# Pair interactions of a recommendation tower: 25 of 39 steps turned to pairs on the partitions, their sums over d done by TensorE

### Which function is being tuned?

```python
e = jnp.stack([tbl_0[ids[:, 0]], ..., tbl_31[ids[:, 31]]], axis=1)
idx_i, idx_j = np.triu_indices(32, k=1)
left = jnp.einsum('bpd,pde->bpe', e[:, idx_i, :], W)
z = jnp.sum(left * e[:, idx_j, :], axis=-1)
h = jnp.concatenate([z, dense_ctx], axis=1)
h = jnp.maximum(h @ W_top1 + b_top1, 0.0)
h = jnp.maximum(h @ W_top2 + b_top2, 0.0)
y = h @ W_top3
```

### Which lines change?

In 25 of the 39 steps (24 steps' worth of 16 pairs, 384 of the 496 pairs) the operands of the pair product are swapped. W is now the stationary operand, 64 rows by 128 columns, which are two pairs, and the turned fields move, 128 samples as columns. A full step is 8 matmuls of 128 columns instead of 2 of 512, and its result has two pairs on the partitions and the batch on the free axis. VectorE multiplies as before, now by the turned fields. The sum over d is done by TensorE: a 128x32 window of a matrix of zeros and ones is the stationary operand and 128 columns of products move, so that two pairs are added into two rows of one 32-row quadrant of an accumulator in PSUM. 16 of these per quadrant and tile, 192 in all, give 3 of the 4 tiles of z already turned. They are issued for two steps at a time, three steps after the later one. The rows of W_top1 are loaded in the new order of features by 89 transfers in place of one. The 14 other steps keep the old layout; ScalarE sums all their pairs, except in one full step, where it sums 4 of each 8 and VectorE the rest. GpSimd's folds are gone. The extra matmuls that only fill TensorE stay in fewer steps, and one tile of z is turned in place of four.

```diff
+Z_LAG = 4
+QUADS, QUAD = 4, 32
+TILE_PIECES = PART // 2
+ADD_LAG = RING
 W_FIRST, W_CHUNK = (6,), 8
-TURN_BANKS = 2
-GATHER_BOUND = 8
-FILL_BLOCKS = range(6, 11)
-TURN_AHEAD = 2
-Z_LAG = 6
+EARLY_TURNS = 6
+GATHER_BOUND = 9
+FILL_BLOCKS = range(8, 11)
+TURN_AHEAD = 1
+COPY_AHEAD = 2
 PICKS = [f for pair in PICK_PAIRS for f in pair]
...
+        self.act = 0 if column else min(ROW_ACT, count) if count == BANK_PAIRS and not self.near else count
...
     fields = [2 * m + 1 for m in sorted(blocks)]
-    return Step(number, block, None, len(fields), [(0, 0, f - 1, f, 1) for f in fields], 1, fields)
+    return Step(number, block, None, len(fields), [(0, 0, f - 1, f, 1) for f in fields], 1, fields, False)
+def by_columns(block, number, count):
+    if count < BANK_PAIRS:
...
     assert len(halves[0]) == len(halves[1]) == PAIRS // 2
...
+    features += range(PAIRS, FEATURES)
+    columns = [step.number for step in steps if step.column]
+    groups = [tuple(columns[n:n + 2]) for n in range(0, len(columns), 2)]
+    pieces, filled = [], [0, 0]
+    for group in groups:
+        first = 0 if filled[0] <= filled[1] else 1
+        those = []
+        for s, side in zip(group, (first, 1 - first)):
+            for n in range(steps[s].count // 2):
+                those += [Piece(s, bank, n, 2 * side + bank, *divmod(filled[side] + n, QUAD // 2)) for bank in range(2)]
+            filled[side] += steps[s].count // 2
+        pieces += sorted(those, key=lambda p: (p.tile, p.q, p.quad))
+    assert len(pieces) % TILE_PIECES == 0 and filled[0] == filled[1] and len(features) % PART == 0
+    assert all(a.tile <= b.tile for a, b in zip(pieces, pieces[1:]))
+    return halves, steps, features, pieces, groups
+HALVES, STEPS, FEATURES_OF_Z, PIECES, GROUPS_OF_TWO = plan()
 HALF_PAIRS = PAIRS // 2
 NSTEPS = len(STEPS)
-FOLDS = [s for s, step in enumerate(STEPS) if step.fold]
-DVE_SUMS = [s for s, step in enumerate(STEPS) if step.act < step.count]
+ROW_STEPS = [s for s, step in enumerate(STEPS) if not step.column]
+COLUMN_STEPS = [s for s, step in enumerate(STEPS) if step.column]
+DVE_SUMS = [s for s in ROW_STEPS if STEPS[s].act < STEPS[s].count]
+ZT = len(PIECES) // TILE_PIECES
+LAST_PIECES = [PIECES[TILE_PIECES * (k + 1) - 1] for k in range(ZT)]
+ADDED_GROUPS = [g for g in GROUPS_OF_TWO if not any(p.step in g for p in LAST_PIECES)]
+ZK = len(FEATURES_OF_Z) // PART
+assert ZT + ZK == KT
...
+def w1_loads():
+    loads = []
+    for s, step in enumerate(STEPS):
+        for bank in range(step.banks):
+            rows = step.pairs_of_bank(bank)
+            if step.column:
+                p = next(p for p in PIECES if p.step == s and p.bank == bank)
+                loads.append((ZK + p.tile, QUAD * p.quad + 2 * p.q, step.count, rows[0]))
+                continue
+            at = step.base + bank * step.count
+            for k in range(step.count):
+                tile, part = divmod(at + k, PART)
+                if k and not step.near and part:
+                    loads[-1] = loads[-1][:2] + (loads[-1][2] + 1, loads[-1][3])
+                else:
+                    loads.append((tile, part, 1, rows[k]))
+    loads.append((ZK - 1, PART - DENSE, DENSE, PAIRS))
+    assert sum(n for _, _, n, _ in loads) == FEATURES
+    return loads
+W1_LOADS = w1_loads()
...
 def fill_columns(s):
     step = STEPS[s]
-    if s == 0 or step.near:
+    if s == 0 or step.near and step.block == MOVED_BLOCK:
         return 384
-    few = step.count <= BANK_PAIRS // 2 and step.block < min(FILL_BLOCKS) + 2
-    return 256 if few or step.block in FILL_BLOCKS and s == first_step(step.block) else 0
-def last_step_of_tile(k):
...
+        z = sb("z", [PART, PART * ZK])
         zT = sb("zT", [PART, KT, ROWS])
+        adder = sb("adder", [PART, 2 * QUAD - 2])
         h1T = sb("h1T", [PART, O1, ROWS])
         h2T = sb("h2T", [PART, O2, ROWS])
         w1 = sb("w1", [PART, KT, HID1])
...
         ends = left[:, :, :, :, :].rearrange("p r h n e -> p r h (n e)")[:, :, :, 0:ROWS]
         h1_acc = [ends[:, (NSTEPS + o // 2) % RING, o % 2, :] for o in range(O1)]
         h2_slot = (NSTEPS + 2) % RING
         h2_acc = ends[:, h2_slot, :, :]
-        y_bank = TILE_USE[0] % TURN_BANKS
-        y_acc = turned[0:1, 1 - y_bank, 0, :]
+        zt_acc = turned[:, 1, :, :]
+        y_acc = turned[0:1, 0, 0, :]
...
@@ -273,7 +381,8 @@
                     load_tables(range(PICKED - LATE_TABLES, PICKED))
                 cols = slice(DIM * first, DIM * end)
                 sp.dma_start(w[:, cols], W[:, cols]).then_inc(w_in[n], 16)
-            sp.dma_start(w1[:, :, :], W_top1.rearrange("(k p) n -> p k n", p=PART)).then_inc(w1_in, 16)
+            for tile, part, count, row in W1_LOADS:
+                sp.dma_start(w1[part:part + count, tile, :], W_top1[row:row + count, :]).then_inc(w1_in, 16)
             sp.dma_start(w2[:, :, :], W_top2.rearrange("(k p) n -> p k n", p=PART)).then_inc(w2_in, 16)
             sp.wait_ge(y_ready, 1)
             sp.dma_start(y.rearrange("b a -> a b"), y_sb[:, :]).then_inc(y_out, 16)
...
                 ).then_inc(fields_in[f // 2], 16)
-            for s in FOLDS:
-                pool.wait_ge(prod_ready, s + 1)
-                terms = prod[:, s % PROD_RING, :, STEPS[s].act:STEPS[s].count, :]
-                for n, width in enumerate(FOLD_WIDTHS):
-                    if n:
-                        pool.wait_ge(halved, FOLDS.index(s) + 1)
-                    fold = nc.gpsimd.tensor_tensor(terms[:, :, :, 0:width], terms[:, :, :, 0:width],
-                                                   terms[:, :, :, width:2 * width], ALU.add)
-                    fold.then_inc(folded if width == FOLD_WIDTHS[-1] else halved, 1)
         @block.tensor
         def _(pe):
             def free_bank(u):
-                if u >= TURN_BANKS:
-                    pe.wait_ge(turned_copied, u - TURN_BANKS + 1)
+                if freed_by(u) is not None:
+                    pe.wait_ge(turned_copied, freed_by(u) + 1)
...
+            def add_group(group):
+                pe.wait_ge(prod_ready, group[-1] + 1)
+                pe.wait_ge(adder_made, 2)
+                those = [p for p in PIECES if p.step in group]
+                for p in those:
+                    if p.tile and p is PIECES[TILE_PIECES * p.tile]:
+                        pe.wait_ge(tile_copied, p.tile)
+                    last = nc.tensor.matmul(zt_acc[QUAD * p.quad:QUAD * p.quad + QUAD, p.tile, :],
+                                            adder[:, QUAD - 2 - 2 * p.q:2 * QUAD - 2 - 2 * p.q],
+                                            prod[:, p.step % PROD_RING, p.bank, 2 * p.n:2 * p.n + 2, :]
+                                            .rearrange("p n b -> p (n b)"),
+                                            start=(p.q == 0), stop=(p.q == QUAD // 2 - 1), skip_group_check=True)
+                last.then_inc(added if group in ADDED_GROUPS else tile_ready, 1)
             def add_tile(k, outs):
-                pe.wait_ge(turned_copied, TILE_USE[k] + 1)
+                if k < ZK:
+                    pe.wait_ge(turned_copied, TILE_USE[k] + 1)
+                else:
+                    pe.wait_ge(tile_copied, k - ZK + 1)
                 for o in outs:
                     last = nc.tensor.matmul(h1_acc[o], w1[:, k, PART * o:PART * o + PART], zT[:, k, :],
-                                            start=(k == KT - 1), stop=(k == 0))
-                    if k == 0:
+                                            start=(k == 0), stop=(k == KT - 1))
+                    if k == KT - 1:
                         last.then_inc(h1_ready[o], 1)
             def find_pair(p):
...
                     pe.wait_ge(turned_copied, FIELD_USE[step.block] + 1)
-                for n, ((bank, half, i, j, count), place) in enumerate(zip(step.pieces, step.places)):
-                    for load in sorted({load_of(place), load_of(place + count - 1)} - loads_seen):
-                        pe.wait_ge(w_in[load], 16)
-                        loads_seen.add(load)
-                    at = slice(DIM * half, DIM * half + DIM)
-                    k = n if step.near else 0
-                    x = x_stat[at, i // 2, :] if half == i % 2 else x_moved[at, :]
-                    last = nc.tensor.matmul(left[:, s % RING, bank, k:k + count, :].rearrange("p n e -> p (n e)"),
-                                            x, w[at, DIM * place:DIM * (place + count)], start=True, stop=True)
+                if step.column:
+                    for n in range(step.count // 2):
+                        for (bank, half, i, j, count), place in zip(step.pieces, step.places):
+                            await_w(place + 2 * n, 2)
+                            at = slice(DIM * half, DIM * half + DIM)
+                            last = nc.tensor.matmul(left[:, s % RING, bank, 2 * n:2 * n + 2, :].rearrange("p n b -> p (n b)"),
+                                                    w[at, DIM * (place + 2 * n):DIM * (place + 2 * n + 2)],
```

(154 more changed lines are left out.)

31 lines of the change are left out of this document (20 added, 11 removed).

### What did one profiled run look like?

The page is one execution under the profiler, slowest core; times in us unless marked ns, Lnnn a source line. Parts: engine busy times, 40 slices in busy tenths (PEclk is TensorE's granted clock), DMA queues, the critical chain, the costliest instruction groups (busy, mean ns, idle before and its releaser), DMA issues.

```text
span 79.4 us, 1401 instructions; the slowest of 8 cores (78.6 to 79.4 us)
## 1 busy us (share of the span) xinstructions
PE 69.5 (87%) x318; PEld 36.5 (46%) x318; DVE 60.7 (76%) x99; ACT 50.6 (64%) x385; POOL 59.0 (74%) x91
## 2 busy tenths in 40 slices
PE   2998897696899699999999799888999999896980
PEld 2394556273255234933344152313592464591950
DVE  0383662746899999769999999999989967995311
ACT  0000601203364569699999799999999999986310
POOL 4479998999899988999840699999999999940000
DMA  0949999999999999999999960000000000000000
GB/s 17 175 128 264 277 244 227 236 337 352 313 285 325 311 292 301 268 319 283 314 268 302 258 242 15 0 0 8 0 0 4 0 0 0 0 0 0 0 0 0
DMA packets 8649, 12.64 MB, mean 159 GB/s; under 512 B 2137, under 2 KB 2906, under 8 KB 8642
## 3 DMA queue, kind: packets, MB, share of 16 engines
q1 hardware_dynamic: 6834, 11.55, 51.2%
q0 software_dynamic: 768, 0.79, 4.5%
q10 hardware_dynamic: 1040, 0.23, 2.0%
HBM read 12.56 MB, written 0.00 MB: 158 GB/s over the span
## 4 chain that ended last, share of the span: by engine, by line
PE 36%; DVE 32%; issue 21%; ACT 7%; DVEq 1%; POOL 1%; POOLq 0%; ACTq 0%
DVE prod L459 20%; PE left L355 11%; PE left L396 11%; DVE z L472 10%; ACT prod L545 6%; PE left L362 6%; PE left L418 2%; PE left L345 1%; PE turned L369 1%; PE left L369 1%; PE turned L326 1%; DVE prod L436 1%; PE turned L338 1%; PE turned L426 1%; ACT x_stat L536 1%
## 5 line engine op out<-in xcount | busy, mean ns | idle before, releaser
L545 ACT ACTIVATE prod<-prod 128x64 f32<-128x64 f32 x180 | 43.4, 246 | 3.3 <-DVE prod L459 3.3
L459 DVE TENSOR_TENSOR prod<-left,rows 128x1024 f32<-128x1024 f32 (+3 forms) x36 | 37.0, 1038 | 3.4 <-PE left L396 2.7
L396 PE MATMUL left<-w,x_stat 64*128 64x512 f32 (+4 forms) x174 | 36.8, 503 | 2.3 <-DVE prod L459 0.7
L545 ACT ACTIVATION_READ_ACCUMULATOR prod<-prod 128x1 f32 x180 | 34.4, 191 | 0.0
L306 POOL TENSOR_TENSOR prod<-prod 128x192 f32<-128x192 f32 (+7 forms) x38 | 24.5, 666 | 5.3 <-DVE prod L459 3.8
L296 POOL DMA_INDIRECT rows<-in_tbl,ids_sb x24 | 22.9, 956 | 5.3 <-issue 4.0
L396 PEld LDWEIGHTS left<-w,x_stat 64*128 64x128 f32 x174 | 15.7, 185 | 16.6 <-issue 8.1
L472 DVE TENSOR_REDUCE z<-prod 128x10 f32<-128x640 f32 (+9 forms) x36 | 17.0, 478 | 0.0
L362 PE MATMUL left<-ident 128*128 128x256 f32 (+2 forms) x30 | 12.4, 497 | 1.6 <-POOL ident L286 1.5
L536 ACT COPY x_stat<-turned 128x128 f32<-128x128 f32 x16 | 4.0, 258 | 11.7 <-PE turned L326 10.6
L295 POOL MEMSET pause<- 128x470 f32 x21 | 10.7, 507 | 0.0
(11 more groups left out here) (34 smaller groups left out, 22.6 us busy)
## 6 DMA issues: line engine op xcount, KB each, us to landing
w<-in_W SPq DMA_DIRECT2D x30, 256.0 KB
whole<-in_tbl SPq DMA_DIRECT2D x8, 224.0 KB
w<-in_W_top SPq DMA_DIRECT2D x1, 1024.0 KB, 16.3
w<-in_W_top SPq DMA_DIRECT2D x1, 512.0 KB, 15.1
rows<-in_tbl,ids_sb POOLq DMA_INDIRECT x24, 6.9
whole<-in_tbl ACTq DMA_DIRECT2D x8, 26.0 KB
w<-in_W SPq DMA_DIRECT2D x1, 192.0 KB
w<-in_W SPq DMA_DIRECT2D x1, 64.0 KB
```

The costliest lines, as they stand in the source:

```text
L396: last = nc.tensor.matmul(left[:, s % RING, bank, k:k + count, :].rearrange("p n e -> p (n e)"), x, w[at, DIM * place:DIM * (place + count ...
L459: nc.vector.tensor_tensor(out.rearrange("p h n e -> p h (n e)"), factor.rearrange("p h n e -> p h (n e)"), fields.unsqueeze(1).broadcast_t ...
L545: last = nc.scalar.activation(terms, terms, ACT.Copy, accum_out=z[:, col:col + 1])
```

### How fast was the old version?

| | |
|---|---|
| time, median of 3 runs | 81.49 us (81.11 to 81.55) |
| the profiled execution's own time | 81.24 us |
| its span, slowest core | 79.4 us (all cores 78.6 to 79.4) |
| granted TensorE clock, every core | 1.00 |
| PE busy | 69.5 us (87%) |
| PEld busy | 36.5 us (46%) |
| DVE busy | 60.7 us (76%) |
| ACT busy | 50.6 us (64%) |
| POOL busy | 59.0 us (74%) |
| DMA | 12.64 MB, mean 159 GB/s |

### Faster or slower?

Slower: a run takes 16.7% more time than it did.

The kernel takes 96.04 us (median; 94.58 to 97.94) against 81.3 us before (80.55 to 81.55): ratio 1.167, with a 95% interval of 1.153 to 1.181. It is slower by a sixth, far outside the range given. Ratios here leave out executions in which a whole die ran longer at a lower clock, or which took over 1.5% more than the fastest of their kernel, so this one rests on 94.58 and 94.81 us.

The account below looks back on a forecast made before the run. TensorE, VectorE and ScalarE shared the pair loop's limit; after the change TensorE alone would set the pace. From 81.5 us, 2.2 less in the end and about 0 to -1 in the loop gave 79.0 us, range 75.0 to 85.5.

Parts of the forecast that it names:

- VectorE has room, so TensorE alone sets the pace: Pair loop: VectorE keeps about 29 of its 45 us of work, so TensorE alone sets the pace.
- A turned full step costs about the same 1.1 us on TensorE: Pair products: 16 passes of 128 columns in two row halves take about 1.1 us, against 1.06 us before.
- The rival that weight loads don't overlap: Full step with sums: 1.9 us instead of 1.6, 7 us more over 24, time 86 us; slower at all had chance 0.35.
- Four quadrants abreast, perhaps 10 to 12 us for all 384 passes of sums: Sums on TensorE: 56 us one after another, 14 us four abreast, perhaps 10 to 12 with short weight loads.
- The loop stays about level: Pair loop: between 44 and 52 us against 48, entered in the sum as about 0 to -1 us.
- fills and turns of z give back 6 to 7 us: TensorE: fewer filling matmuls and three turns of z saved give back about 6 to 7 us.
- lost waiting 2 to 4 more: Pair loop: waiting that goes away gives back some 2 to 4 us more.
- The end gains 2.2 us: After the last product: 24 short passes and one copy replace ScalarE's sums and the turn of z, saving 2.2 us.

### Why was the prediction wrong?

**Main cause.** The sums over d were moved onto the one engine that had no room. With 168 of the 192 zero-one products left out, the cores at the full clock took 75.4 us in the median in place of 83.7, against 78.3 in the kernel before. (In both of the first two kernels W_top1 came by one transfer and VectorE had part of ScalarE's early sums back.) The second cause, of about the same size on the slowest core, is TensorE's granted clock, full (2.4 GHz) in one case and half (1.2 GHz) in the other: in the profile of the changed kernel core 3 kept it and took 85.6 us, core 7 fell to 0.50 at about 31 us, for some 13 us, and took 92.4. Without any such fall the loss is still there: with more filling matmuls in the early steps, two executions in which the clock stayed at 0.98 or more took 90.1 and 90.2 us, against 80.9 for the kernel before and 96.04 for the changed one.

**VectorE has room, so TensorE alone sets the pace: right.** From 48 to 70 us TensorE was busy 22.0 of 22 us and VectorE 15.6.

**A turned full step costs about the same 1.1 us on TensorE, since 16 passes of 128 columns run in two row halves: right.** Two steps took 1.99 us, 62 ns a pass, where a pass over all 128 rows took 145 ns. The rival that weight loads don't overlap, with 1.9 us for a full step and its sums, did not come about: that took 1.5 us.

**Four quadrants abreast, perhaps 10 to 12 us for all 384 passes of sums: about 2 us too low.** They took 13.6 us on a full-clock core (the chain's pieces added up): 31.6 ns a pass in eight of the thirteen groups, 39 in three, 50 and 67 in the two small ones. The Trainium skill (TensorEngine Tiling (Array Packing), Key Properties) says that tiles work independently and can load weights and multiply in parallel; the trace agrees, with 32 passes in 1.01 us.

**The loop stays about level, since fills and turns of z give back 6 to 7 us and lost waiting 2 to 4 more: wrong, it lost 5.0 us.** The term that failed most is the waiting. Busy times from the product of step 2 to that of step 38, core 1 before and core 3 after:

```profile
20.26:69.92 49.66, 46.81 (x215) 21.48 (x215) 46.66 (x67) 44.04 (x352) 42.38 (x63) 1.00 0.55 162
...
18.64:73.27 54.63, 51.93 (x809) 41.25 (x809) 36.34 (x37) 28.34 (x216) 19.92 (x28) 1.00 0.49 145
```

The sums added 12.4 us of TensorE's time there and the pair products 1.4 us; fills and turns of z gave back 6.3 us, as forecast, and 1.3 us of the first layer moved behind the loop (the records overlap, so these terms add up to some 1 us too much). But TensorE had had only 2.9 us of idle time in the stretch to give, and had 2.7 after. The idle time now stood in the early steps, where ScalarE held the copies of the turned fields behind its sums (up to 0.95 us at a time): from step 2 to step 13 it took 19.7 us where it had taken 18.0. With part of ScalarE's early sums given back to VectorE, the full-clock cores took 84.6 us in the median in place of 86.2. From step 13 on TensorE was busy without a break. GpSimd's folds had let full steps of VectorE begin 1.26 to 1.39 us apart there, and now a full step took 1.5 us of TensorE, plus its share of transposes and small steps.

**The end gains 2.2 us: wrong, with the wrong sign; it lost 2.9.** This was the dearest miss on a full-clock core, 5.1 us. I priced only what depends on the last product, as 24 short passes and a copy (12 passes hang on it in the trace, 0.80 us), and I took all of ScalarE's 2.51 us of last sums as coming after the last product; they began at 69.95 us, 0.03 us after that product did, so that only 1.6 us of them came after it. But on a saturated engine everything that is queued ahead of them counts too. Before, the first layer's 24 early passes ran from 68.6 to 71.6 us, mostly beside VectorE's last products and ScalarE's last sums; after, those 3.1 us and 1.25 us of sums of the steps before stood in line after the last pair products, behind a wait of 0.85 us for W_top1.

**The 89 transfers of W_top1 were left out of the sum.** They took 0.36 to 0.48 us each to issue, 32 to 42 us in all, so that the queue was done with them only at 62 to 73 us. With the early steps in the old layout, putting back one transfer took the time from 89.74 to 85.57 us. In the changed kernel itself the cost was mostly hidden: 0.85 us of waiting on core 3, none on the slowest core, which was late anyway.

**The clock was left out of the sum.** It had been 1.00 on all cores of the profile before, and I took that for given. But that belonged to the kernel: of 160 core spans of the kernel before in 20 executions, one had a lower clock (0.979); of 40 in five executions of the changed kernel, 23 had (0.91 to 0.98). On the slowest core TensorE stood idle for 2.34 us ahead of step 8, and the next 13 us ran at about half the clock: at step 11 core 7 was 7.8 us behind core 3, after starting level at step 3. With only the later half turned (which also put back the filling matmuls of two blocks) and one transfer, four of five executions took 85.0 to 86.1 us. With the early steps turned too, five of six took 93.1 to 95.8 us and one 89.34, though on full-clock cores the two kernels had medians of 82.5 and 83.7 us. So turning the early steps cost some 1 us on a full-clock core and mostly some 8 us on the one that decides the time.

**What stays open** is why the gap ahead of step 8 comes. It came on some cores only, with TensorE's results taken up by VectorE and ScalarE up to 2.2 us late, in the longest cases by both within 0.03 us of each other, while DMA was at a share of 1.0; each time TensorE had issued 158 matmul passes (160 with more fills), so it belongs to a place in the program. It didn't come with the sums left out, where gaps of 0.96 and 1.03 us stood on one core after passes 235 and 237 instead. ScalarE's large batches of sums are ruled out as its cause, since it stayed (1.71 us) with them back on VectorE. The gap alone doesn't decide the clock either: with more fills cores 1 and 3 had gaps of 1.57 and 1.42 us and kept the clock at 1.00, and so did all eight cores with only the later half turned, after idling for 1.5 us at about 38 us; but in the changed kernel cores 0 and 2 fell to about 0.5 at about 35 us with no gap over 0.95. With more fills around the gaps one core fell to 0.93 in two of four executions and none below 0.98 in the others, where in the changed kernel at least one core had 0.91 to 0.93 in each of five; why the clock falls isn't shown.

### What carries over to other kernels?

Before moving work to an engine, price the stage in which it will run, not its average: TensorE was 87% busy in the mean, a fifth of that filling matmuls, and stood idle for only 2.9 of the 49.7 us of the loop. Add up the queue of the saturated engine to the end, not only what depends on the last datum. And where eight cores must finish together, look at the slowest one: a gap that one core in eight has, or a queue of many short transfers that is late on some of them, is the time of the kernel.

### What did the hardware show that was not expected?

- A zero-one sum of 128 rows into 32 columns took 31.6 ns a pass with four quadrants in turn, against 145 ns for a 128x128 pass one after another, both float32 with 128 moving columns: a little more than four abreast, weight loads included.
- The same 89 small transfers took 31.75 us to issue on core 0 and 39.91 us on core 7 of one execution, and cores 1, 3, 5 and 7 were the slow ones (39.9 to 41.6 us), cores 0, 2, 4 and 6 the fast (31.8 to 33.3 us).
- With only the later half turned, idle stretches of TensorE of 3.11 and 2.24 us ahead of the first layer were followed by 4 us at a clock of 0.57 and 0.62 in the mean, and ones of 2.57 and 2.08 us on two other cores of the same execution by the full clock.
